# Attention tail by pairs of tiles, output projection from fp16 parts, a new engine order, and GpSimd converting the next group's mask first

## The chip, the cores and the metric

The program runs on all 8 cores of one Trainium2 chip, the same instructions on each. The metric is the device time of the slowest core in microseconds. A core has TensorE (PE; its weight loads are shown apart as PEld), VectorE (DVE), ScalarE (ACT), GpSimd (POOL) and the DMA queue of SyncE (SPq). Each engine works through its own list of instructions in order, and waits on semaphores that other engines or transfers count up.

## The reference

A gated cross-attention block and a product-key feed-forward block on 128 sequences of 64 rows with 128 features:

```
Q, K, V = layernorm(x) @ W_q.T, ctx @ W_k.T, ctx @ W_v.T      (16 heads of 8)
scores = Q K / sqrt(8) - slope_h * (q_pos - k_pos);  scores = -inf where mask == 0
e = exp(scores - max);  attn = e / (1 + sum(e))
x = x + tanh(g_xattn) * (attn V) @ W_o.T
x = x + tanh(g_ffn) * ffn(layernorm(x))                       (batch statistics over all rows, top-8 experts)
```

The feed-forward block needs the mean and variance over all rows of the second layernorm, so every core computes the attention of all 128 sequences, and the feed-forward part only for its own 16.

## The kernel before

The rows form T = 64 tiles of 128 rows (two sequences each); four tiles are a group, so there are NG = 16 groups. Three stages follow each other: a preparation of some 35 us, the attention loop over the tiles to about 290 us, and the feed-forward part to the end.

In the attention loop each engine has its own `step(k)`, called for k = 0 to T + 3, with g the group of k and s its place in it (0 to 3). For tile k, PE writes the mask term and the scores into PSUM banks 3 and 4 (`scores`), DVE takes the row maximum and subtracts it (`shifted_scores`), ACT takes the exponential, PE transposes the result (`probs_T`, one step later), ACT copies it to SBUF, and PE multiplies it with V (`values`, two steps later). The tail of a tile is then: DVE adds 1 to the sum of exponentials, takes the reciprocal and multiplies (`attended`), PE transposes the 128 x 128 result (`attn_turn`), ACT copies it (`attn_out`), PE multiplies it with W_o in fp32 (`attn_wo`), DVE adds it to X (`residual`), and the statistics of the new rows follow (`x2_stats`).

Once per group PE also makes Q, K and V of the group after next (`project_q`, `project_k`, `project_v`), and transposes the normalised rows of a later group (`x_turn`) and those of the second layernorm of an earlier one (`z_turn`). Q and K pass through DRAM: GpSimd makes their low halves (`q_low`, `k_low`), SyncE stores both halves (`q_to_dram`, `k_to_dram`) and loads them back in the layout of the scores with 13 transfers (`k_operands`, `q_operands`); `scores` of a group's first tile waits for all of them.

GpSimd runs one loop with an iteration per group. Iteration g of the kernel before holds, in this order: mean, variance and root for both layernorms (`ln_variance`, `ln_root`), the normalised rows of the second layernorm (`normalise_z(g - 2)`), `q_low(g + 2)`, half of `normalise_x(g + 3)`, `k_low(g + 2)`, the other half, the mask of group g + 1 turned from int32 into a bf16 term (`mask_term`), and the low half of the context (`c_low(g + 3)`). `ln_variance(g + 1)` waits for the statistics of the tiles up to 4g - 5 (`stat2_ok`), and `x_turn(g + 3)` on PE waits for the rows that `normalise_x(g + 3)` makes.

The mask comes in pieces of eight tiles, thus for two groups, into three slots. SyncE's list has the load of a piece in every second iteration, behind the two stores of that iteration:

```
if g + 2 < NG:
    q_to_dram(g + 2)
    k_to_dram(g + 2)
if g % 2 == 0 and g // 2 + 1 < T // XPIECE:
    load_mask(g // 2 + 1)
```

So the piece for groups g + 2 and g + 3 is issued, for even g, right behind `k_to_dram(g + 2)`, which itself waits for `k_low(g + 2)`.

Of the kernel before, what the change touches and what calls it, by code (L numbers as in the profile page):

```python
# [7 lines left out]
F16 = mybir.dt.float16  # L8
# [49 lines left out]
CTX_W_SCALE = 2.0 ** 6  # L58
K_SCALE = QK_SCALE / (CTX_SCALE * CTX_W_SCALE)
# [51 lines left out]
def gated_block(nc, x, ctx_T, kpos, mask_T, g_x, g_f, wq_T, wk_T, wv_T, wo_T, gamma, beta, w_ffn, keys_T,  # L111
# [10 lines left out]
    with es:  # L122
# [10 lines left out]
        idb = sb("idb", [P, P], BF16)  # L133
# [25 lines left out]
        ln_b = sb("ln_b", [P, 2 * G4])  # L159
        minus_half = sb("minus_half", [P, 1])  # L160
# [52 lines left out]
        den = carve([P, H])  # L213
        aT = carve([P, P])
# [13 lines left out]
        WvP = zcarve([P, 2, D], F16)  # L228

# [48 lines left out]
        attn_T, attn_T_sb, wo_ok, x2_ok = (sem(n) for n in ("attn_T", "attn_T_sb", "wo_ok", "x2_ok"))  # L278
# [187 lines left out]
        def _(pool):  # L466
            pool.memset(idf, 0.0).then_inc(ids, 1)
            pool.memset(idb, 0.0).then_inc(ids, 1)
            pool.memset(idh, 0.0).then_inc(ids, 1)
            pool.wait_ge(ids, 3)  # L470
            for m in (idf, idb, idh):
                pool.affine_select(out=m, in_=m, compare_op=ALU.not_equal, fill=1.0, base=0,
                                   pattern=[[-1, P]], channel_multiplier=1).then_inc(ids, 1)

            pool.memset(minus_half, -0.5).then_inc(ids, 1)
            for par in range(2):
                pool.memset(Qp[par].rearrange("p g c s t -> p (g c s t)").bitcast(F32), 0.0).then_inc(zeros, 1)
# [68 lines left out]
            def mask_term(g):  # L546
# [6 lines left out]
            pool.wait_ge(ids, 7)  # L553
# [23 lines left out]
            for g in range(NG + 1):  # L577
                if g >= 1:
# [114 lines left out]
        def _(act):  # L693
# [65 lines left out]
            def step(k):  # L759
                g, s = divmod(k - 1, G4)  # L760
# [3 lines left out]
                elif k <= T + G4:  # L764
                    if s == 0 and g + 2 < NG:
                        q_high(g + 2)
                    if s == 1 and g + 2 < NG:
                        k_high(g + 2)
                    if s == 2 and g + 2 < NG:
                        v_out(g + 2)  # L770
                    if s == 2 and g + 3 < NG:
                        c_high(g + 3)
                    if s == 3 and g + 3 < NG:
                        x_out(g + 3)
                    if s == 3 and g >= 2:
                        z_out(g - 2)
# [12 lines left out]
                if 3 <= k < T + 3:  # L789
                    attn_out(k - 3)  # L790
# [76 lines left out]
        def _(pe):  # L867
            pe.wait_ge(ids, 6)
# [33 lines left out]
            def z_turn(g, bank=1):  # L902
# [606 lines left out]
```

## Time and profile before

| | |
|---|---|
| time, median of 3 runs (lowest to highest) | 441.25 us (441.08 to 442.6) |
| the profiled execution: its own time | 437.88 us |
| its span on the slowest core, core 2 | 436.1 us |
| spans of the eight cores | 432.7 to 436.1 us |
| busy in the span: DVE, PE, ACT, POOL | 87%, 79%, 60%, 55% |
| attention loop in the span | about 35 to 290 us |

An instruction's row gives its start in the span, its duration, engine, line, operation and operands, and in brackets the idle time before it with what ended it. Instructions of one engine overlap a little, so what one of them takes from its engine is the distance to the next start; the prediction calls that its pitch.

### The profile page before, as it was taken

Reading aid. Unit: us, or ns where it says so; the run is one execution under the profiler, and the core shown is the slowest. Engines: PE = TensorE matmul, PEld = TensorE weight load, DVE = VectorE, ACT = ScalarE, POOL = GpSimd, SP = SyncE. Lnnn points to the kernel's source line nnn. Section 1 sums busy time; section 2 is a strip of 40 time slices with the busy share of each in tenths; the row PEclk is TensorE's granted clock in tenths of the full one; section 3 lists DMA queues with packets and bytes.
Section 4 is the critical chain, followed back from the end, with each engine's and each line's share of the span. In section 5 each row is a group of like instructions: output and inputs, shape, how many; then the busy total and the mean of one; then the engine's idle time right before and its main releaser. Section 6 shows DMA issues by size and latency. Waiting matters only on the chain.

```text
span 436.1 us, 15057 instructions; the slowest of 8 cores (432.7 to 436.1 us)
## 1 busy us (share of the span) xinstructions
PE 344.0 (79%) x5684; PEld 284.0 (65%) x5684; DVE 379.8 (87%) x1314; ACT 263.0 (60%) x561; POOL 238.0 (55%) x483
## 2 busy tenths in 40 slices
PE   0446899999999999999999998889992041659885
PEld 0223877877887887787787787778660041549875
DVE  5455989999999999999999899984699999999972
ACT  2154888989888888888888985563563011311110
POOL 5841658797798987777778746424114544100000
PEclk9865999999999999999999999996897555657669
DMA  6547753743743653843553435500000000000000
GB/s 159 144 109 194 201 134 100 203 116 101 210 103 90 197 150 89 206 124 112 139 125 104 120 104 129 164 3 1 2 1 1 1 1 2 2 3 3 15 14 26
DMA packets 54487, 40.33 MB, mean 92 GB/s; under 512 B 7440, under 2 KB 46352, under 8 KB 54416
## 3 DMA queue, kind: packets, MB, share of 16 engines
q1 hardware_dynamic: 54416, 39.38, 33.3%
q8 instruction: 46, 0.75, 0.8%
q14 instruction: 25, 0.20, 0.2%
HBM read 29.92 MB, written 9.18 MB: 90 GB/s over the span
## 4 chain that ended last, share of the span: by engine, by line
PE 37%; DVE 29%; ACT 18%; issue 9%; DMA 3%; POOL 2%; SPq 1%; ACTq 0%; DVEq 0%; POOLq 0%
PE PS L949 7%; PE PS L937 7%; ACT AR L787 6%; DVE AR L1393 5%; PE PS L961 4%; ACT AR L730 4%; DVE A L1323 4%; ACT AR L782 4%; PE PS L881 4%; PE PS L1104 3%; DVE AR L1238 3%; DVE AR L1261 3%; DVE AR L1380 3%; PE PS L921 2%; DVE AR L1349 2%
## 5 line engine op out<-in xcount | busy, mean ns | idle before, releaser
L782 ACT ACTIVATE AR<-PS 128x512 f32<-128x512 f32 x128 | 69.5, 596 | 38.1 <-PE PS L937 37.6
L1261 DVE TENSOR_REDUCE AR<-PS 128x16 f32<-128x1024 f32 x64 | 77.6, 1213 | 10.0 <-PE PS L927 10.0
L1238 DVE TENSOR_TENSOR AR<-PS,AR 128x512 f32<-128x512 f32 x128 | 82.5, 686 | 2.2
L949 PE MATMUL PS<-AR 128*64 128x18 f32 x2048 | 71.5, 212 | 12.8 <-ACT AR L782 6.4
L949 PEld LDWEIGHTS PS<-AR 128*64 128x64 f32 x2048 | 66.0, 138 | 17.8 <-ACT AR L782 11.0
L787 ACT ACTIVATE AR<-AR 128x512 f32<-128x512 f32 x128 | 73.7, 631 | 0.0
L937 PE MATMUL PS<-idf,AR 128*128 128x128 f32 x512 | 66.9, 274 | 0.0
L937 PEld LDWEIGHTS PS<-idf,AR 128*128 128x128 f32 x512 | 58.3, 142 | 0.1
L523 POOL TENSOR_SCALAR AR<-X,ln_mean,ln_rstd 128x128 f32<-128x128 f32 x112 | 49.3, 453 | 1.6
L1323 DVE TENSOR_TENSOR A<-AR,iota 128x4096 f16<-128x4096 f16 x16 | 36.9, 2310 | 0.0
L858 ACT ACTIVATE AR<-PS 128x512 f16<-128x512 f32 x16 | 9.4, 595 | 40.8 <-PE PS L1085 40.8
L961 PE MATMUL PS<-AR 128*128 128x128 f32 x128 | 31.5, 328 | 1.6 <-ACT AR L743 0.4
L927 PEld LDWEIGHTS PS<-AR 64*128 64x128 f16 x1024 | 27.9, 113 | 6.7 <-issue 0.5
L550 POOL TENSOR_SCALAR AR<-AR 128x512 bf16<-128x512 int32 x16 | 31.3, 1954 | 1.4
L921 PE MATMUL PS<-idb,AR 64*128 64x512 bf16 x128 | 26.7, 393 | 5.4 <-DMA AR<-q_d 4.7
L1058 PE MATMUL PS<-idh,planes 128*128 128x128 f16 x80 | 8.9, 312 | 26.9 <-POOL planes L657 16.8
L927 PE MATMUL PS<-AR 64*128 64x64 f16 x1024 | 28.5, 195 | 0.0
L1085 PEld LDWEIGHTS PS<-AR,A 64*128 64x128 f16 x1024 | 18.6, 114 | 15.1 <-DVE A L1323 13.1
L1085 PE MATMUL PS<-AR,A 64*128 64x16 f16 x1024 | 19.8, 176 | 10.7 <-DVE AR L1432 9.5
L506 POOL TENSOR_TENSOR ln_pow<-ln_var,minus_half 128x8 f32<-128x8 f32 (+1 forms) x18 | 26.9, 1493 | 1.4
L1058 PEld LDWEIGHTS PS<-idh,planes 128*128 128x128 f16 x80 | 8.4, 147 | 28.9 <-POOL planes L657 18.3
L889 PE MATMUL PS<-A 128*128 128x512 f16 x48 | 14.2, 409 | 14.5 <-DVE A L1210 11.5
(140 smaller groups left out, 756.3 us busy)
## 6 DMA issues: line engine op xcount, KB each, us to landing
AR<-k_d SPq DMA_DIRECT2D x96, 64.0 KB, 3.3
AR<-q_d SPq DMA_DIRECT2D x96, 64.0 KB, 3.7
X<-in_x SPq DMA_DIRECT2D x8, 512.0 KB, 6.8
AR<-in_ctx_T SPq DMA_DIRECT2D x16, 256.0 KB, 5.5
AR<-in_mask_T SPq DMA_DIRECT2D x8, 512.0 KB, 4.8
k_d<-AR SPq DMA_DIRECT2D x16, 256.0 KB, 2.5
q_d<-AR SPq DMA_DIRECT2D x16, 256.0 KB, 2.4
AR<-kpos_d SPq DMA_DIRECT2D x16, 128.0 KB, 4.9
```

Of the source, the lines that this page charges most:

```text
L523: pool.tensor_scalar(dst[:, t, :], X[:, G4 * g + t, :], ln_mean[:, n % 2, i:i + 1], ln_rstd[:, n % 2, i:i + 1], ALU.add, ALU.mult).then_in ...
L782: act.activation(e_sb[:, 512 * n:512 * n + 512], PS[:, 5 + n, :], ACT.Copy).then_inc(e_T_sb, 1)
L787: act.activation(e[:, 512 * n:512 * n + 512], e[:, 512 * n:512 * n + 512], ACT.Exp, scale=1.0 / SCORE).then_inc(probs, 1)
L921: pe.matmul(PS[:, 3 + n, :].rearrange("p (h k) -> p h k", k=S), mb[par][r, t], idb[r, r].unsqueeze(1).broadcast_to([64, HG, S]), start=Tru ...
L927: last = pe.matmul(PS[:, 3 + n, S * h:S * h + S], Qp[par][r, h].rearrange("p c s t -> p (c s) t")[:, :, t], Kp[par][r, h, t], start=False, ...
L937: last = pe.transpose(PS[:, 5 + n, c * P:c * P + P], E[i % 2][:, 2 * p:2 * p + 2, :].rearrange("p h k -> p (h k)"), idf)
L949: last = pe.matmul(PS[64 * c:64 * c + 64, 7, 18 * p:18 * p + 18], ET[i % 2][:, p, 64 * c:64 * c + 64], Vt[g % VBUFS][:, t, c, p], start=Tr ...
L961: pe.matmul(wo_place(i), aT, WoT, start=True, stop=True).then_inc(wo_ok, 1)
L1085: last = pe.matmul(PS[:, 2 * (n % RING) + a, 2 * LO * t:2 * LO * t + 2 * LO], A[r, n % A_SLOTS, u, :, k], Bm[p % 2].rearrange("p u c l k - ...
L1238: dve.tensor_tensor(E[i % 2][:, hs, :], PS[:, 3 + n, :].rearrange("p (h k) -> p h k", k=S), rows(smax[:, hs], S), ALU.subtract).then_inc(s ...
L1261: dve.tensor_reduce(smax, PS[:, 3:5, :].rearrange("p b (h k) -> p (b h) k", k=S), AX.X, ALU.max).then_inc(max_ok, 1)
L1323: dve.tensor_tensor(A[:, n % A_SLOTS], of_unit(hi16[:, p], gi).unsqueeze(2).broadcast_to(shape), iota.unsqueeze(1).broadcast_to(shape), AL ...
```

## The change

The tail now works on pairs of tiles. `values` writes both tiles of a pair side by side into one PSUM bank (bank 7 or 0 in turn), on top of ones that an extra matmul (`ones`, `idh`) puts into the columns of the sums, so that DVE no longer adds 1. `attended`, `attn_out` and `residual` handle 256 columns at once, in every second step. `attn_out` gives the fp16 high half of the transposed result, a new DVE operation `attn_low` its low half, and `attn_wo` multiplies fp16 halves with fp16 halves of W_o (`WoP`, made once by DVE before the loop): six 128 x 128 products for a pair in place of one fp32 product for each tile. The scale of the mask moves from GpSimd into the diagonal (`masked`) that PE multiplies with. The statistics of new rows (`x2_stats`) are taken for two tiles at a time, in steps s = 0 and s = 2. ACT's, PE's and DVE's steps are put in a new order, and so is GpSimd's iteration, which begins with `mask_term(g + 1)`. SyncE's list stays as it was.

```diff
         @block.gpsimd
...
-                pool.tensor_scalar(mb[g % 2], maskI[:, n % MASK_SLOTS, at:at + G4], 0.0, MASKED, ALU.is_equal,
-                                   ALU.mult).then_inc(mask_ok, 1)
+                pool.tensor_scalar(mb[g % 2], maskI[:, n % MASK_SLOTS, at:at + G4], 0.0, None, ALU.is_equal).then_inc(mask_ok, 1)
...
             for g in range(NG + 1):
+                if g + 1 < NG:
+                    mask_term(g + 1)
                 if g >= 1:
                     if g <= 2:
                         pool.wait_ge(xn_first, 4 * (g + 1))
                     ln_variance(g + 1)
                     ln_root(g + 1)
+                if g + 3 < NG:
+                    normalise_x(g + 3, range(G4))
+                    c_low(g + 3)
+                if g + 2 < NG:
+                    q_low(g + 2)
                 if g >= 2:
                     normalise_z(g - 2)
                 if g + 2 < NG:
-                    q_low(g + 2)
-                if g + 3 < NG:
-                    normalise_x(g + 3, range(0, 2))
-                if g + 2 < NG:
                     k_low(g + 2)
-                if g + 3 < NG:
-                    normalise_x(g + 3, range(2, G4))
-                if g + 1 < NG:
-                    mask_term(g + 1)
-                if g + 3 < NG:
-                    c_low(g + 3)
                 number_table(g)
...
         @block.scalar
...
-            def attn_out(i):
-                wait(act, attn_T, i + 1)
-                wait(act, wo_ok, i)
-                act.activation(aT, PS[:, 0, 0:P], ACT.Copy).then_inc(attn_T_sb, 1)
+            def attn_out(pr):
+                wait(act, attn_T, pr + 1)
+                wait(act, wo_ok, pr)
+                act.activation(aP[:, 0], PS[:, tail_bank(pr), 0:2 * P], ACT.Copy, scale=ATTN_SCALE).then_inc(attn_hi, 1)
...
         @block.tensor
...
+                if i % 2 == 0:
+                    wait(pe, x2_ok, i // 2 - 1)
+                    pe.matmul(PS[:, tail_bank(i // 2), 0:2 * (HD + 1) * H].rearrange("p (n e) -> p n e", e=HD + 1)[:, :, HD],
+                              idh, ones, start=True, stop=False, skip_group_check=True)
...
-            def attn_wo(i):
-                pe.wait_ge(attn_T_sb, i + 1)
-                wait(pe, x2_ok, i if i <= T - 4 else i - 1)
-                pe.matmul(wo_place(i), aT, WoT, start=True, stop=True).then_inc(wo_ok, 1)
+            def attn_wo(pr):
+                if pr == 0:
+                    pe.wait_ge(wkv_ok, 3)
+                pe.wait_ge(attn_lo, pr + 1)
+                for j in range(2):
+                    for of_a, of_w in PRODUCTS:
+                        last = pe.matmul(wo_place(pr)[:, P * j:P * j + P], aP[:, of_a, P * j:P * j + P], WoP[:, of_w],
+                                         start=(of_a, of_w) == PRODUCTS[0], stop=(of_a, of_w) == PRODUCTS[-1])
+                last.then_inc(wo_ok, 1)
...
-                if s == 3 and g + 3 < NG:
+                if s == 2 and g + 3 < NG:
                     pe.wait_ge(k_hi, g + 3)
                     x_turn(g + 3)
+                if s == 3 and g + 3 < NG:
+                    pe.wait_ge(v_sb, g + 3)
+                    project_q(g + 3)
...
         @block.vector
...
-            def attended(i):
-                dve.wait_ge(av_ok, i + 1)
-                o = PS[:, 7, 0:144].rearrange("p (h e) -> p h e", e=HD + 1)
-                dve.tensor_scalar(den, o[:, :, HD], 1.0, None, ALU.add).then_inc(den_ok, 1)
-                dve.wait_ge(den_ok, 2 * i + 1)
-                dve.reciprocal(den, den).then_inc(den_ok, 1)
-                dve.wait_ge(den_ok, 2 * i + 2)
-                wait(dve, attn_T, i - 1)
-                dve.tensor_tensor(attn[:, i % 2], o[:, :, 0:HD], rows(den, HD), ALU.mult).then_inc(attn_ok, 1)
...
+            def attended(pr):
+                dve.wait_ge(av_ok, 2 * pr + 2)
+                o = PS[:, tail_bank(pr), 0:2 * (HD + 1) * H].rearrange("p (t h e) -> p t h e", t=2, e=HD + 1)
+                dve.reciprocal(den, o[:, :, :, HD]).then_inc(den_ok, 1)
+                dve.wait_ge(den_ok, pr + 1)
+                wait(dve, attn_T, pr)
+                dve.tensor_tensor(attn, o[:, :, :, 0:HD], rows(den, HD), ALU.mult).then_inc(attn_ok, 1)
+
+            def attn_low(pr):
+                dve.wait_ge(attn_hi, pr + 1)
+                dve.scalar_tensor_tensor(aP[:, 1], PS[:, tail_bank(pr), 0:2 * P], ATTN_SCALE, aP[:, 0], ALU.mult,
+                                         ALU.subtract).then_inc(attn_lo, 1)
...
-                if 4 <= k < T:
-                    x2_stats(k - 4)
...
+                if s in (0, 2) and 6 <= k <= T:
+                    for i in (k - 6, k - 5):
+                        x2_stats(i)
```

GpSimd, kernel before, the middle of the loop: from the end of one iteration's root to the start of the next iteration. L523 are normalised rows (first z, then x in two halves), L536 is `q_low`, L540 `k_low`, L550 `mask_term`, L544 `c_low`, L489 the first instruction of `ln_variance`.

```order
L515 TENSOR_TENSOR ln_rstd<-ln_a,ln_pow 128x8 [waits ln_step]
L523 TENSOR_SCALAR AR<-X,ln_mean,ln_rstd 128x128 [waits z_T,ln_step]
L523 TENSOR_SCALAR AR<-X,ln_mean,ln_rstd 128x128 x3
L536 TENSOR_TENSOR AR<-AR 128x512 [waits q_hi]
L523 TENSOR_SCALAR AR<-X,ln_mean,ln_rstd 128x128 [waits x_T]
L523 TENSOR_SCALAR AR<-X,ln_mean,ln_rstd 128x128
L540 TENSOR_TENSOR AR<-AR 128x512 [waits k_hi]
L523 TENSOR_SCALAR AR<-X,ln_mean,ln_rstd 128x128 [waits x_T]
L523 TENSOR_SCALAR AR<-X,ln_mean,ln_rstd 128x128
L550 TENSOR_SCALAR AR<-AR 128x512 [waits scores_ok,in_m5]
L544 TENSOR_TENSOR A<-AR,A 128x512 [waits c_hi]
L489 TENSOR_TENSOR ln_mean<-ln_in 128x8 [waits stat2_ok,stat1_ok]
```

GpSimd, changed kernel, the same place. L531 are the rows (first x, then z), L552 is `c_low`, L544 `q_low`, L548 `k_low`, L558 `mask_term`, L497 the first instruction of `ln_variance`.

```order
L523 TENSOR_TENSOR ln_rstd<-ln_a,ln_pow 128x8 [waits ln_step]
L531 TENSOR_SCALAR AR<-X,ln_mean,ln_rstd 128x128 [waits x_T,ln_step]
L531 TENSOR_SCALAR AR<-X,ln_mean,ln_rstd 128x128 x3
L552 TENSOR_TENSOR A<-AR,A 128x512 [waits c_hi]
L544 TENSOR_TENSOR AR<-AR 128x512 [waits q_hi]
L531 TENSOR_SCALAR AR<-X,ln_mean,ln_rstd 128x128 [waits z_T]
L531 TENSOR_SCALAR AR<-X,ln_mean,ln_rstd 128x128 x3
L548 TENSOR_TENSOR AR<-AR 128x512 [waits k_hi]
L558 TENSOR_SCALAR AR<-AR 128x512 [waits scores_ok,in_m6]
L497 TENSOR_TENSOR ln_mean<-ln_in 128x8 [waits stat2_ok,stat1_ok]
```

`k_low` moved from the middle to the last place of the iteration, and `mask_term`, with its wait for a mask piece (in_m), stands between it and the next `ln_variance`.

SyncE, the changed kernel (the list is the same before), around one mask load. L379 is `k_to_dram`, L365 `load_mask`, L360 and L369 load x and the context, L389, L394 and L403 are the 13 operand loads.

```order
L379 DMA k_d<-AR 128x1024 [waits k_sb,qk_in0]
L365 DMA AR<-in_mask_T 128x1024 [waits mask_ok]
L360 DMA X<-in_x 128x8x128
L369 DMA AR<-in_ctx_T 128x512 [waits c_sb]
L389 DMA AR<-k_d 16x8x256 [waits k_wr,scores_ok]
L389 DMA AR<-k_d 16x8x256 x5
L394 DMA AR<-kpos_d 32x8x256
L403 DMA AR<-q_d 16x8x256 [waits q_wr]
L403 DMA AR<-q_d 16x8x256 x5
```

Nothing moved here: the mask load and the operand loads stay queued behind the store that waits for `k_low` (k_sb).

DVE, kernel before, steps s = 3 and s = 0 in a row. L1261 is the row maximum, L1238 the subtraction, L1254 `residual`, L1244, L1246 and L1249 `attended`, L1144 `x2_stats`, L1195 the statistics of z, L1138 those of x.

```order
L1261 TENSOR_REDUCE AR<-PS 128x16 [waits scores_ok]
L1238 TENSOR_TENSOR AR<-PS,AR 128x512 [waits e_T,max_ok]
L1238 TENSOR_TENSOR AR<-PS,AR 128x512
L1254 SCALAR_TENSOR_TENSOR X<-PS,gates,X 128x128 [waits wo_ok]
L1244 TENSOR_SCALAR AR<-PS 128x16 [waits av_ok]
L1246 RECIPROCAL AR<-AR 128x16 [waits den_ok]
L1249 TENSOR_TENSOR attn<-PS,AR 128x128 [waits attn_T,den_ok]
L1144 BN_STATS ln_in<-X 128x6 [waits x2_ok]
L1195 BN_STATS z_stats<-PS 128x6 [waits z_T]
L1261 TENSOR_REDUCE AR<-PS 128x16 [waits scores_ok]
```

DVE, changed kernel, steps s = 3 (from its maximum on) and s = 0. L1287 is the maximum, L1270 `attn_low`, L1257 the subtraction, L1276 `residual`, L1263 and L1266 `attended`, L1212 the statistics of z, L1161 `x2_stats`.

```order
L1287 TENSOR_REDUCE AR<-PS 128x16 [waits scores_ok]
L1270 SCALAR_TENSOR_TENSOR AR<-PS,AR 128x256 [waits attn_hi]
L1257 TENSOR_TENSOR AR<-PS,AR 128x512 [waits e_T,max_ok]
L1257 TENSOR_TENSOR AR<-PS,AR 128x512
L1276 SCALAR_TENSOR_TENSOR X<-PS,gates,X 128x256 [waits wo_ok]
L1263 RECIPROCAL AR<-PS 128x32 [waits av_ok]
L1266 TENSOR_TENSOR attn<-PS,AR 128x256 [waits attn_T,den_ok]
L1287 TENSOR_REDUCE AR<-PS 128x16 [waits scores_ok]
L1257 TENSOR_TENSOR AR<-PS,AR 128x512 [waits e_T,max_ok]
L1257 TENSOR_TENSOR AR<-PS,AR 128x512
L1212 BN_STATS z_stats<-PS 128x6 [waits z_T]
L1161 BN_STATS ln_in<-X 128x6 [waits x2_ok,var_ok]
```

The statistics that GpSimd's `ln_variance` waits for (L1144 before, L1161 now) moved from the end of step s = 3 to the end of step s = 0 of the next group, behind a maximum, two subtractions and the statistics of z.

## Rows read from the trace of the kernel before

**Rows 1.** Busy time per engine, 150 to 200 us (columns: PE, PEld, DVE, ACT, POOL, PEclk, DMA, GB/s)

```profile
150.00:200.00 50.00, 47.94 (x836) 40.37 (x833) 48.03 (x114) 43.73 (x97) 39.40 (x78) 1.00 0.52 143
```

**Rows 2.** PE in order of time, one group (start us, duration us, engine, line)

```profile
160.45 0.39 PE L921 MATMUL PS<-idb,AR 64*128 64x512 bf16 x2
...
162.17 0.49 PE L961 MATMUL PS<-AR 128*128 128x128 f32 x2
...
162.49 1.04 PE L937 MATMUL PS<-idf,AR 128*128 128x128 f32 x8
...
163.91 0.60 PE L876 MATMUL PS<-idf,AR 128*128 128x128 f32 x4
...
164.44 0.39 PE L921 MATMUL PS<-idb,AR 64*128 64x512 bf16 x2
...
165.52 1.11 PE L949 MATMUL PS<-AR 128*64 128x18 f32 x32 [0.42 <-ACT AR L782]
...
168.99 0.39 PE L921 MATMUL PS<-idb,AR 64*128 64x512 bf16 x2
...
175.79 0.83 PE L898 MATMUL PS<-A 128*128 128x128 f16 x12
...
176.56 0.39 PE L921 MATMUL PS<-idb,AR 64*128 64x512 bf16 x2
```

**Rows 3.** DVE in order of time, the same group

```profile
164.97 0.68 DVE L1195 BATCH_NORM_STATS2 z_stats<-PS 128x6 f32<-128x512 f32 x1
...
165.57 1.21 DVE L1261 TENSOR_REDUCE AR<-PS 128x16 f32<-128x1024 f32 x1
...
166.81 1.29 DVE L1238 TENSOR_TENSOR AR<-PS,AR 128x512 f32<-128x512 f32 x2
...
168.01 0.34 DVE L1254 SCALAR_TENSOR_TENSOR X<-PS,gates,X 128x128 f32<-128x128 f32 x1
...
168.27 0.17 DVE L1244 TENSOR_SCALAR AR<-PS 128x16 f32<-128x16 f32 x1
...
168.47 0.25 DVE L1246 RECIPROCAL AR<-AR 128x16 f32<-128x16 f32 x1
...
168.76 0.29 DVE L1249 TENSOR_TENSOR attn<-PS,AR 128x128 f32<-128x128 f32 x1
...
168.97 0.28 DVE L1144 BATCH_NORM_STATS2 ln_in<-X 128x6 f32<-128x128 f32 x1
...
169.68 1.23 DVE L1261 TENSOR_REDUCE AR<-PS 128x16 f32<-128x1024 f32 x1 [0.24 <-PE PS L927]
```

**Rows 4.** GpSimd in order of time, the same group

```profile
164.44 1.16 POOL L544 TENSOR_TENSOR A<-AR,A 128x512 f16<-128x512 f32 x1 [1.48 <-ACT AR L704]
...
165.56 0.21 POOL L489 TENSOR_TENSOR ln_mean<-ln_in 128x8 f32<-128x8 f32 x1
...
170.17 1.76 POOL L523 TENSOR_SCALAR AR<-X,ln_mean,ln_rstd 128x128 f32<-128x128 f32 x4
...
174.99 1.16 POOL L540 TENSOR_TENSOR AR<-AR 128x512 f16<-128x512 f32 x1 [1.07 <-ACT AR L710]
...
177.10 1.95 POOL L550 TENSOR_SCALAR AR<-AR 128x512 bf16<-128x512 int32 x1
```

**Rows 5.** SyncE's queue in order of time, from the same group on

```profile
176.22 0.33 SPq L372 DMA_DIRECT2D k_d<-AR  x1
176.60 1.12 SPq L358 DMA_DIRECT2D AR<-in_mask_T  x1
...
183.45 4.86 SPq L396 DMA_DIRECT2D AR<-q_d  x6
```

**Rows 6.** The mask load's line on core 2: issue to landing

```profile
DMA to landing us min/median/max: 3.9/4.4/5.9
```

**Rows 7.** The mask load's line on core 0: issue to landing

```profile
DMA to landing us min/median/max: 4.4/6.3/7.6
```

**Rows 8.** The line of q's operand loads, core 2, 60 to 250 us

```profile
DMA to landing us min/median/max: 2.3/4.1/5.8
```

More of the change, by code:

```diff
@@ L159, in gated_block @@
         ln_b = sb("ln_b", [P, 2 * G4])
+        ones = sb("ones", [P, 2 * H], F16)
         minus_half = sb("minus_half", [P, 1])
@@ L228, in gated_block @@
         WvP = zcarve([P, 2, D], F16)
+        WoP = zcarve([P, 2, D], F16)
         carve, at = carver(AR, WORDS)
@@ L763, in step @@
                     c_high(2)
[L764 to L772, printed above, removed]
[L773 to L776 removed]
+                if k == 1:
+                    q_high(2)
+                if s == 0 and 3 <= g + 2 < NG:
+                    q_high(g + 2)
+                if s == 1 and g >= 3:
+                    z_out(g - 3)
+                if s == 2 and g + 2 < NG:
+                    k_high(g + 2)
+                if s == 3 and g + 3 < NG:
+                    x_out(g + 3)
+                if s == 3 and g + 2 < NG:
+                    v_out(g + 2)
                 if 1 <= k <= T:
@@ L996, in step @@
                     pe.wait_ge(v_sb, 2)
-                if 2 <= k < T + 2:
+                    project_q(2)
+                if s == 0 and g >= 3:
+                    wait(pe, x_T_sb, min(NG, g + 3))
+                    z_turn(g - 3)
+                if s == 0 and 4 <= k < T + 3:
+                    attn_turn(k // 2 - 2)
+                if s != 0 and 2 <= k < T + 2:
                     values(k - 2)
-                if k == T + 2:
-                    attn_turn(k - 3)
-                if 4 <= k:
-                    attn_wo(k - 4)
                 if 1 <= k < T + 1:
                     probs_T(k - 1)
-                if 3 <= k < T + 2:
-                    attn_turn(k - 3)
+                if s == 0 and 2 <= k < T + 2:
+                    values(k - 2)
+                if s == 2 and 4 <= k < T + 3:
+                    attn_turn(k // 2 - 2)
+                if s in (1, 3) and 5 <= k:
+                    attn_wo((k - 5) // 2)
                 if k in (T, T + 1):
                     ffn_keys(k - T)
-                if s == 0 and g + 2 < NG:
+                if s == 1 and g + 2 < NG:
                     wait(pe, z_stat, g - 2)
                     wait(pe, z_sb, min(OG, g - 2))
-                    project_q(g + 2)
-                if s == 1 and g + 2 < NG:
                     project_k(g + 2)
@@ L1258, in step @@
                 g, s = divmod(k, G4)
+                if s == 3:
+                    for i in (k - 1, k):
+                        if i + 2 * XPIECE < T:
+                            x_stats(i + 2 * XPIECE)
                 if k < T:
@@ L1262, in step @@
                                       ALU.max).then_inc(max_ok, 1)
+                if s in (1, 3) and 5 <= k:
+                    attn_low(k // 2 - 2)
                 if k < T:
```

117 lines of the change are left out of this document (62 added, 55 removed).

## The prediction

> **What bounds the kernel now.** I read the busy times by stage first, then one group of the attention loop engine by engine, then the queue that feeds it. From 150 to 200 us DVE is busy for 48.0 of 50 us and PE for 47.9, at full granted clock [rows 1]: two engines without room, in lockstep. The reader should see in PE's list that a group takes 16.11 us (scores at 160.45 and 176.56) and that little of it is idle: 0.42 us for ACT's copy at 165.52, a few tenths elsewhere, 0.7 in all [rows 2]. DVE goes from one tile to the next with one gap of 0.24 us [rows 3]. GpSimd and SyncE's queue look idle enough, but they have dates to keep: the root of the layernorms starts 1.1 us after the scores of the group's first tile (165.56 against 164.44), the rows for PE's `x_turn` follow at 170.17, `k_low` ends at 176.15, the store of K starts at 176.22, the mask load at 176.60, and the last operand load is issued at 188.3 [rows 2, 4, 5]. All are early: the group that needs the operands starts its scores two groups after 164.44, at 196.7, and the mask loaded at 176.60 is read first an iteration after 177.10, some 16 us later.
>
> **The change, part by part.** Times below count from the scores of a group's first tile; a group with even number is "even".
>
> PE. A tile's `attn_wo` has a pitch of 0.32 us (162.17 to 162.49), 1.28 a group. Now it is two times six fp16 products; twelve of that shape take 0.77 (175.79 to 176.56) [rows 2]. Two matmuls of ones add some 0.14. PE saves about 0.37 a group: 16.11 less 0.7 idle less 0.37 is 15.0 us of work. With a few tenths of waiting I take 15.2 as PE's own pace.
>
> DVE. A tile's tail now costs 0.26 + 0.20 + 0.29 + 0.21 = 0.96 us (168.01 to 168.97), 1.92 a pair. For a pair I interpolate: 128 columns take 0.29 to 0.34, 512 take 0.69 (half of 1.29 with overlap), so 256 take 0.41 to 0.46, with pitches of 0.33 to 0.38 [rows 3]. Residual, multiplication and the new low part are 1.1, the reciprocal of 32 sums 0.25 to 0.4: 1.42 together, 0.5 less a pair, 1.0 a group. DVE too falls to about 15. ACT's copy is one for two at nearly the same sum. So the tail itself would let the loop run near 15.2.
>
> GpSimd's statistics. They come later. In step s = 0 DVE does the maximum (it can start 0.69 after the scores, as at 168.99 and 169.68), pitch 1.24, two subtractions 1.20, z statistics 0.60, two row statistics some 0.5 [rows 2, 3]: 4.2, and 4.3 for GpSimd's start, where it was 1.1.
>
> GpSimd's list. From there: variance and root 4.6 (165.56 to 170.17), four rows of x 1.75, `c_low` 1.15, `q_low` 1.15 (shape of `k_low`), four rows of z 1.75, `k_low` 1.15 [rows 4]: 11.55, so `k_low` ends at 15.85, where it was 11.7. What is queued behind it matters: SyncE's store of K, then the mask load, then the 13 operand loads.
>
> The mask. `mask_term` now stands directly behind `k_low` on GpSimd. In the iterations of odd groups it needs a piece whose load SyncE issues 0.45 us after `k_low` ends (176.15 to 176.60) [rows 4, 5]. The slack of 16 us is gone: GpSimd stands still until the piece lands, 4.4 us in the median on this core and 3.9 to 5.9 [rows 6], 6.3 on core 0 [rows 7]; two more cores lie near core 0, the other five near this one. Queued behind that wait on GpSimd are the variance and root, and the rows of `x_turn`, for which PE, in order, waits with everything else.
>
> What this makes of a pair of groups, from an even group's first scores: `k_low` ends at 15.85, the mask load starts at 16.3, lands at 20.7 (4.4), the conversion (1.95, as now [rows 4]) ends at 22.7, variance and root at 27.3, rows of x at 29.05. PE's `x_turn` takes 0.53 (163.91 to 164.44), and then comes step s = 3, about 3.85: the present step with `project_q` takes 4.55 (164.44 to 168.99), less 0.42 idle and some 0.3 for transposes that leave it and short waits [rows 2]. The next even group starts at 33.4. Two groups now take 32.2. PE left to itself would want that `x_turn` at 15.2 + 10.7 = 25.9 (its work up to the end of step s = 2's projections): it waits some 3 us there, or a part of it already at the odd group's first scores. So a pair costs 29.0 us plus the landing of the mask. The conversion loses one of its two operations; the same 512 columns with one operation cost `k_low` 1.16, so 1.2 to 1.95 bounds it. I take 1.95, the row of the same form.
>
> Rule against row: the mask load is read now about 16 us after its issue, and in the changed kernel at once [rows 4, 5]. The Trainium skill, page "DMA: Bandwidth & Descriptors", section "Rules for kernel authors", advises issuing a transfer early, computing, and waiting late, which speaks against this order. That page's section "Anatomy of one DMA — SWDGE (gpsimd) path" fits a transfer at 2.0 us plus its bytes at 436 GB/s, for transfers issued from GpSimd; for 512 KB an estimate is 3.2 us, and by it a pair would take 32.2 us, as now. This trace has 3.9 at the least, beside other loads in the queue, and the rows decide.
>
> The sum. Odd groups 3, 5, 7, 9 and 11 have both the wait and an `x_turn`: five pairs. (Group 1 meets it before the pace is set; group 13 has no `x_turn`.) With 4.4 us a pair is 1.2 longer, 6.0 in all; with core 0's 6.3 it is 3.1 longer, 15.5 in all. The metric is the slowest core, but which loads collide will shift with the new timing, so I take the middle, 5.3 us: 34.3 a pair, 2.1 longer, +10.5. The other six groups (0, 1, 12 to 15) can gain up to 16.1 - 15.2 = 0.9 each; I take half, -2.7. After the last scores the tail of a pair is longer than that of a tile by the low part (0.46), three wider operations (0.12 each) and a handover: +1.0. Together +8.8 us. WoP and the ones are made while DVE and GpSimd wait before the first scores, at no cost; without that cover 0.8 us. Profiled: 437.9 + 8.8 = 446.7; the median of the runs lies 3.4 higher, so 441.25 + 8.8 = 450.
>
> **The rivals.**
>
> The mask is no wait, and the operands of Q and K bind (faster). That holds if the piece lands in under 3.2 us, or sooner still if the conversion is short. Then the next path is `k_low` at 15.85, operand issues to 188.3, 12.1 after the store's (176.22), landing of the last 3.5 after that (4.1 from an issue of 0.6; 2.3 to 5.8) [rows 5, 8]: 31.5 for two groups, 0.35 a group under now. Ten groups 3.5, with the ends 1.7: 436. For it: nothing waits on a mask in this trace. Against it: no landing under 3.9. If this path were free as well, PE's pace of 15.2 would give 10 x 0.9 + 1.7, so 430.5; two paths would have to be short together, and I give that little.
>
> The wait is paid back in full (no change). With 3.9 us and a conversion of 1.2 a pair takes 32.15, the loop's middle costs nothing and the ends give 1.7: 439.5. For it: five cores near 4.4. Against: every slower core and every late landing counts.
>
> The pairs save nothing on DVE (the change doesn't do what it says): its sum stays at 16, but PE waits for `x_turn` beyond that, so the time stays near 450 to 453. This doesn't decide the sign.
>
> The wait at its long end: 6 to 7 us on the slowest core in every pair, 35 to 36: 456 to 460.
>
> **How the numbers follow.** Forecast, mask wait at 4.4 to 6.3: 445 to 455, chance 0.60. Long end: 0.08. No change: 0.15. Operands bind: 0.12; PE's pace: 0.05. Faster by over 0.5% (under 439.05; 2.2 us is about what a measurement of this kernel can tell): 0.17. Within 0.5%: 0.15. Slower: 0.68. The range from 437 to 457 leaves out most of the faster cases and a part of the long end, under 2 in 10.
>
> **What would show it.** GpSimd's `mask_term` idle for 4 to 6 us on a mask transfer in every second iteration, and not in the others; PE idle for 2 to 3 us before `x_turn`'s transposes in odd groups, released by GpSimd's rows; groups that alternate, pairs of 33 to 35.5 us; a DVE share well under 96% in mid-loop. In even groups the first scores should wait at most about 1 us for operands. Wrong would be: mask waits short or absent; `x_turn` without a wait; groups of one length below 16.1, which is one of the faster cases; or a stall that begins elsewhere, at ACT's copies or the V projection, which I hold to be covered.

## The result, and the profile of the changed kernel

The changed kernel takes 465.14 us (median of 4 runs, 460.91 to 466.63) against 441.16 us for the kernel before in the same runs (440.25 to 442.6): a ratio of 1.0555, 95% interval 1.0509 to 1.0602. It is slower by 24.0 us, where 8.8 were forecast. Sign and place were right; the size was far off, above the range and above the rival of the long end. Times are medians of all runs, while ratios leave out slow executions, in which one die shows a lower granted clock and a longer span, or which take over 1.5% more than the fastest of their kernel (three of eleven in e2, five of six in e5).

The page of the profiled execution (460.91 us; span 459.1 us on core 0, the slowest; 445.9 to 459.1 on the eight cores): the granted clock in 40 slices, then three groups with busy time, mean ns of one, and the idle time before them.

```profile
PEclk9999999959987997997997999999599555656779
...
L1287 DVE TENSOR_REDUCE AR<-PS 128x16 f32<-128x1024 f32 x64 | 78.0, 1219 | 40.4 <-PE PS L932 40.1
...
L558 POOL TENSOR_SCALAR AR<-AR 128x512 bf16<-128x512 int32 x16 | 24.3, 1519 | 38.6 <-DMA AR<-in_mask_T 38.5
...
L881 PE MATMUL PS<-idf,AR 128*128 128x128 f32 x64 | 12.7, 333 | 20.6 <-POOL AR L531 15.3
```

The stretch of [rows 1] on core 0 of the changed kernel, same columns:

```profile
150.00:200.00 50.00, 46.95 (x816) 39.75 (x817) 42.68 (x86) 40.64 (x86) 32.63 (x65) 0.93 0.46 127
```

DVE went from 48.0 busy of 50 us to 42.7, so it is no bound any more. PE's 46.95 us are not full work either: 816 matmuls where there were 836, at a granted clock of 0.93. GpSimd's `mask_term` (L558) stands idle 38.6 us for the mask, PE's `x_turn` (L881) 20.6 us, most of it for GpSimd's rows, and DVE's maximum (L1287) 40.4 us for PE's scores. The reader should not pass over the first line: the granted clock has slices of 5 to 8 tenths in mid-loop. The kernel before has 1.00 there [rows 1].

Where the 23.0 us between the two profiled spans lie (core 0 after, core 2 before; from the start of one group's first maximum to that of the next):

| | before | after | difference | forecast |
|---|---|---|---|---|
| start to first maximum | 36.6 | 35.6 | -1.0 | 0 |
| groups 3 to 12 (five pairs) | 161.0 | 187.3 | +26.2 | +10.5 |
| other groups, to the last maximum | 90.2 | 87.4 | -2.7 | -2.7 |
| last maximum to the end | 148.3 | 148.8 | +0.5 | +1.0 |

The groups 3 to 12 take 22.6, 15.35, 23.9, 15.3, 20.7, 15.35, 21.3, 15.3, 22.0, 15.35 us: they alternate, and a pair takes 37.5 us in the mean where 34.3 was forecast. The whole error is in that one line.

One pair step by step, on core 2, the core of [rows 2 to 5]. An even group's first scores start at 138.42. GpSimd first (columns as in [rows 4]):

```profile
142.80 0.21 POOL L497 TENSOR_TENSOR ln_mean<-ln_in 128x8 f32<-128x8 f32 x1 [3.29 <-DVE ln_in L1161]
...
153.06 1.16 POOL L548 TENSOR_TENSOR AR<-AR 128x512 f16<-128x512 f32 x1
158.87 1.52 POOL L558 TENSOR_SCALAR AR<-AR 128x512 bf16<-128x512 int32 x1 [4.65 <-DMA AR<-in_mask_T]
160.36 0.21 POOL L497 TENSOR_TENSOR ln_mean<-ln_in 128x8 f32<-128x8 f32 x1
...
164.95 1.74 POOL L531 TENSOR_SCALAR AR<-X,ln_mean,ln_rstd 128x128 f32<-128x128 f32 x4
```

SyncE's queue there, with the mask load behind the store of K as in [rows 5], and that line's landing on core 0, which answers to [rows 7]:

```profile
154.29 0.33 SPq L379 DMA_DIRECT2D k_d<-AR  x1
154.67 0.42 SPq L365 DMA_DIRECT2D AR<-in_mask_T  x1
```

```profile
DMA to landing us min/median/max: 4.2/5.6/6.5
```

And PE from the end of step s = 2 to the next even group (L926 are the first matmuls of a tile's scores, L957 `values`, L942 the transposes of the probabilities, L886 `project_q`):

```profile
163.62 0.83 PE L903 MATMUL PS<-A 128*128 128x128 f16 x12
167.11 0.60 PE L881 MATMUL PS<-idf,AR 128*128 128x128 f32 x4 [2.65 <-POOL AR L531]
167.64 0.39 PE L926 MATMUL PS<-masked,AR 64*128 64x512 bf16 x2
...
168.22 1.78 PE L957 MATMUL PS<-AR 128*64 128x18 f32 x32
169.93 1.97 PE L942 MATMUL PS<-idf,AR 128*128 128x128 f32 x8
...
172.33 2.02 PE L886 MATMUL PS<-AR 128*128 128x512 f32 x2
174.29 0.61 PE L926 MATMUL PS<-masked,AR 64*128 64x512 bf16 x2
```

Counted from 138.42, GpSimd's root starts at 4.4 (forecast 4.3), `k_low` ends at 15.8 (15.85), the mask load is issued at 16.25 (16.3), PE's `x_turn` ends at 29.2 (29.4 with this load's landing of some 4.2). Up to here these dates are within 0.2 us, the last of them with two differences that cancel: the conversion was 0.43 us shorter than taken, and `x_turn` began 0.42 us after the end of its rows (166.69). Then step s = 3 takes 6.65 us, from 167.64 to 174.29, where 3.85 was forecast. No instruction is added and none waits: `values` takes 1.78 us where [rows 2] have 1.11 for the same 32 products, and `project_q` 2.02 where it takes 1.08 in e3 below. The granted clock in pieces of this stretch (columns of [rows 1]):

```profile
164.45:167.11 2.66, 0.01 (x2) 0.14 (x2) 0.90 (x5) 1.86 (x5) 2.47 (x7) 1.00 0.66 149
167.11:168.20 1.09, 1.09 (x22) 0.79 (x21) 0.00 (x0) 0.46 (x1) 1.09 (x2) 1.00 0.05 16
168.20:174.29 6.09, 6.09 (x55) 4.46 (x50) 3.92 (x7) 3.85 (x9) 5.06 (x7) 0.52 0.39 130
174.29:175.20 0.91, 0.91 (x19) 0.60 (x18) 0.00 (x0) 0.81 (x2) 0.00 (x0) 0.50 0.13 50
175.20:178.00 2.80, 2.80 (x53) 2.60 (x47) 2.60 (x4) 1.61 (x4) 0.00 (x0) 1.00 0.31 92
```

PE stood still for 2.7 us; about a microsecond after it began again the clock fell from 1.00 to 0.5, the lower of its two levels (1.2 in place of 2.4 GHz), and stayed there for 7 us. The wait of 2.7 us cost as much again. Over groups 3 to 12 the eight cores spent 20 to 41 us at the lower level, core 0 the most; in the kernel before no core spent any.

### The profile page after: what moved, and what is told of

It is laid out like the page before. It is cut to its first block, busy times and chain, and to the rows that moved or that the text cites. A ratio compares the mean times of both kernels' runs of the same rounds, so it can differ in the third digit from the quotient of the medians.

```text
span 459.1 us, 14857 instructions; the slowest of 8 cores (445.9 to 459.1 us)
## 1 busy us (share of the span) xinstructions
PE 360.3 (78%) x5780; PEld 294.0 (64%) x5780; DVE 367.1 (80%) x1189; ACT 260.1 (57%) x529; POOL 230.2 (50%) x484
## 3 DMA queue, kind: packets, MB, share of 16 engines
q1 hardware_dynamic: 54416, 39.38, 32.2%
## 4 chain that ended last, share of the span: by engine, by line
DVE 28%; PE 25%; POOL 23%; issue 16%; DMA 3%; SPq 2%; ACT 2%; POOLq 0%; DVEq 0%; ACTq 0%
POOL AR L531 6%; DVE A L1355 5%; DVE AR L1425 4%; PE PS L942 4%; POOL ln_pow L514 4%; PE PS L957 4%; PE PS L886 3%; DVE AR L1412 3%; DVE AR L1287 2%; PE PS L1121 2%; POOL AR L558 2%; PE PS L881 2%; DVE AR L1381 2%; DVE AR L1257 2%; PE PS L926 2%
## 5 line engine op out<-in xcount | busy, mean ns | idle before, releaser
L1287 DVE TENSOR_REDUCE AR<-PS 128x16 f32<-128x1024 f32 x64 | 78.0, 1219 | 40.4 <-PE PS L932 40.1
L1257 DVE TENSOR_TENSOR AR<-PS,AR 128x512 f32<-128x512 f32 x128 | 82.2, 684 | 1.2
L942 PE MATMUL PS<-idf,AR 128*128 128x128 f32 x512 | 74.8, 293 | 3.0 <-issue 3.0
L957 PE MATMUL PS<-AR 128*64 128x18 f32 x2048 | 75.2, 217 | 0.0
L957 PEld LDWEIGHTS PS<-AR 128*64 128x64 f32 x2048 | 68.8, 144 | 4.3
L942 PEld LDWEIGHTS PS<-idf,AR 128*128 128x128 f32 x512 | 60.1, 149 | 4.8 <-issue 3.3
L531 POOL TENSOR_SCALAR AR<-X,ln_mean,ln_rstd 128x128 f32<-128x128 f32 x112 | 49.3, 457 | 1.6
L558 POOL TENSOR_SCALAR AR<-AR 128x512 bf16<-128x512 int32 x16 | 24.3, 1519 | 38.6 <-DMA AR<-in_mask_T 38.5
L932 PEld LDWEIGHTS PS<-AR 64*128 64x128 f16 x1024 | 29.1, 115 | 7.3 <-issue 1.9
L926 PE MATMUL PS<-masked,AR 64*128 64x512 bf16 x128 | 29.0, 411 | 4.9 <-DMA AR<-q_d 4.1
L497 POOL TENSOR_TENSOR ln_mean<-ln_in 128x8 f32<-128x8 f32 (+1 forms) x18 | 3.9, 218 | 57.3 <-DVE ln_in L1161 48.4
L932 PE MATMUL PS<-AR 64*128 64x64 f16 x1024 | 30.4, 200 | 0.0
L881 PE MATMUL PS<-idf,AR 128*128 128x128 f32 x64 | 12.7, 333 | 20.6 <-POOL AR L531 15.3
L1102 PE MATMUL PS<-AR,A 64*128 64x16 f16 x1024 | 19.8, 176 | 10.5 <-DVE AR L1464 9.3
L926 PEld LDWEIGHTS PS<-masked,AR 64*128 64x128 bf16 x128 | 6.9, 94 | 32.0 <-issue 16.0
```

What stands on the lines that cost most here:

```text
L531: pool.tensor_scalar(dst[:, t, :], X[:, G4 * g + t, :], ln_mean[:, n % 2, i:i + 1], ln_rstd[:, n % 2, i:i + 1], ALU.add, ALU.mult).then_in ...
L926: pe.matmul(PS[:, 3 + n, :].rearrange("p (h k) -> p h k", k=S), mb[par][r, t], masked[r, r].unsqueeze(1).broadcast_to([64, HG, S]), start= ...
L932: last = pe.matmul(PS[:, 3 + n, S * h:S * h + S], Qp[par][r, h].rearrange("p c s t -> p (c s) t")[:, :, t], Kp[par][r, h, t], start=False, ...
L942: last = pe.transpose(PS[:, 5 + n, c * P:c * P + P], E[i % 2][:, 2 * p:2 * p + 2, :].rearrange("p h k -> p (h k)"), idf)
L957: last = pe.matmul(PS[64 * c:64 * c + 64, tail_bank(i // 2), at + 18 * p:at + 18 * p + 18], ET[i % 2][:, p, 64 * c:64 * c + 64], Vt[g % VB ...
L1102: last = pe.matmul(PS[:, 2 * (n % RING) + a, 2 * LO * t:2 * LO * t + 2 * LO], A[r, n % A_SLOTS, u, :, k], Bm[p % 2].rearrange("p u c l k - ...
```

## The experiments

The theory: GpSimd's wait for the mask makes PE wait at `x_turn`, and the lower clock that follows doubles the price. Its rivals: the new order of the other engines costs it; the landing of the mask costs by itself, wherever the wait stands; the clock's fall costs nothing that would not be lost anyway. All edits are to the changed kernel, but for one.

**e1: the mask load at the start of SyncE's iteration.**

```diff
@@ SyncE, for g in range(NG)
+    if g % 2 == 0 and g // 2 + 1 < T // XPIECE:
+        load_mask(g // 2 + 1)
     if g + 3 < NG:
         load_ctx(g + 3)
...
-    if g % 2 == 0 and g // 2 + 1 < T // XPIECE:
-        load_mask(g // 2 + 1)
```

> The changed kernel with one move: SyncE issues the mask load of an even iteration at that iteration's start, some 15 us ahead of the store of K behind which it stood. Theory A (the load's place behind the store that waits for k_low, together with mask_term at the head of GpSimd's list, is what made the kernel slower): GpSimd no longer waits on a mask transfer, no 3 us gap before x_turn in odd groups, a pair of groups takes 31 to 32 us instead of 36 to 38, and the time is 436 us (432 to 441). Theory B (the work by pairs or the late row statistics cost the time by themselves, and the mask wait only fills idle time): the time stays above 455 us.

Measured: 437.2 us, ratio 0.9922 (0.9883 to 0.9961). One load issued earlier gives back 28 us and passes the kernel before by 0.8%. GpSimd's wait for the mask and PE's for `x_turn` are gone, most groups take 15.3 us, odd and even. What is left are single late groups, and the slowest core changes from one execution to the next; on core 4, the slowest of the profiled one, a group takes 19.45 us. Its first scores and the operand loads ahead of them:

```profile
132.96 0.39 PE L926 MATMUL PS<-masked,AR 64*128 64x512 bf16 x2 [3.10 <-DMA AR<-q_d]
```

```profile
121.76 8.29 SPq L403 DMA_DIRECT2D AR<-q_d  x6
```

Six operand loads of q took 8.29 us to issue (4.86 in [rows 5]). So the second path of the prediction, `k_low` and the operands, is what binds next.

**e3: the same wait, but PE kept at work.** In the odd groups from 3 on, PE makes 34 fp16 products of no use (128 x 128, some 2 us) where it would stand still. GpSimd and the mask are as in the changed kernel.

```diff
     if s == 2 and g + 3 < NG:
         pe.wait_ge(k_hi, g + 3)
+        if g % 2 == 1 and g >= 3:
+            for _ in range(34):
+                pe.matmul(PS[:, 2, 0:P], idh, idh, start=True, stop=True)
         x_turn(g + 3)
```

> The changed kernel, with 34 extra fp16 128 x 128 matmuls (0.064 us each at full clock, 2.2 us) on PE in odd groups from 3 on, in front of x_turn's wait, into a bank that x_turn then overwrites; all waits stay. Theory C (after the 3 us without work PE's granted clock is halved, and the next step takes 6.7 us instead of 3.9): the gap is filled, the clock stays, about 2.7 us a pair come back, five pairs: 450 to 454 us. Rival (the long step after the gap is long because ACT or DVE run late): no gain, 463 us or more.

Measured: 447.71 us, ratio 1.0152 (1.0093 to 1.0211), a little less than the 450 to 454 expected. Work added to PE makes the kernel 17 us faster. An odd group on core 1:

```profile
161.09 2.07 PE L1041 MATMUL PS<-idh 128*128 128x128 f16 x34 [0.36 <-ACT AR L714]
163.80 0.66 PE L881 MATMUL PS<-idf,AR 128*128 128x128 f32 x4 [0.64 <-POOL AR L531]
164.38 0.39 PE L926 MATMUL PS<-masked,AR 64*128 64x512 bf16 x2
...
164.97 1.11 PE L957 MATMUL PS<-AR 128*64 128x18 f32 x32
...
167.28 1.08 PE L886 MATMUL PS<-AR 128*128 128x512 f32 x2
168.29 0.39 PE L926 MATMUL PS<-masked,AR 64*128 64x512 bf16 x2
```

```profile
POOL AR L558 <- DMA AR<-in_mask_T: 27.0, 6, 5.5
```

GpSimd still waits for the mask (27.0 us in six waits), and PE could begin no earlier, but step s = 3 takes 3.91 us (164.38 to 168.29), in all five odd groups, and `values` is back at 1.11. Pairs take 32.7 to 33.8 us on this core and 33.4 in the mean of all eight, the forecast's value for a landing of 4.4 us, and the time falls to 447.7, beside the forecast of 450. The granted clock is 1.00 through groups 3 to 12 on every core. Those groups together became 13.6 us shorter in the mean of the eight cores, 11.0 us of it in the odd groups' step s = 3. The clock is the missing term.

**e2: the statistics of the newest rows at the head of step s = 0 on DVE.** This starts GpSimd's root earlier and leaves the mask load where it is.

```diff
+    if s == 0:
+        wait(dve, var_ok, min(g + 1, NG + 1))
+    if s == 0 and 6 <= k <= T:
+        for i in (k - 6, k - 5):
+            x2_stats(i)
... (maximum, subtractions, statistics of z)
-    if s == 0:
-        wait(dve, var_ok, min(g + 1, NG + 1))
-    if s in (0, 2) and 6 <= k <= T:
+    if s == 2 and 6 <= k <= T:
```

> The changed kernel with one move on DVE: the statistics of the two newest rows are taken at the head of step s = 0, in front of the row maximum, instead of at its end; the mask load stays where it is. Theory A in its two-part form (the mask wait does harm only because GpSimd's chain starts 2.9 us later than it could): GpSimd still waits some 4 us for the mask in odd groups, but the rows for x_turn are ready at about 25.5 us of a pair, before PE asks for them at 25.9; time 432 to 441 us. If the mask wait alone is the cause, whatever the statistics do: above 455 us.

Measured: 445.74 us, ratio 1.0093 (1.0051 to 1.0134): 19 us better than the change, some 5 worse than the upper end expected. Two rows of GpSimd on core 1, whose span is 432.7 us:

```profile
150.77 1.52 POOL L558 TENSOR_SCALAR AR<-AR 128x512 bf16<-128x512 int32 x1 [5.26 <-DMA AR<-in_mask_T]
...
174.05 1.17 POOL L552 TENSOR_TENSOR A<-AR,A 128x512 f16<-128x512 f32 x1 [2.09 <-ACT AR L708]
```

The wait for the mask is as long as before, but ends earlier for PE: `x_turn` waits 0.9 to 1.7 us, and in three of the five odd groups on this core step s = 3 stays at 3.9; in the other two the clock still falls and it takes 5.5. The gain was also cut by a wait that I had not seen: GpSimd's `c_low` (L552) now comes before ACT has made its half (6.4 us in five waits), and holds up `k_low` and all that is queued behind it. e9 below moves `c_low` alone and confirms it.

**e4: the kernel before, with `mask_term` at the head of GpSimd's iteration** (the one part of the change alone).

```diff
     for g in range(NG + 1):
+        if g + 1 < NG:
+            mask_term(g + 1)
         if g >= 1:
...
-        if g + 1 < NG:
-            mask_term(g + 1)
```

> The kernel before with one move: GpSimd's mask_term(g + 1) stands at the head of its iteration, nothing else changes. Theory A: in that list k_low is followed by two rows of x and c_low, so that the mask load, issued right behind k_low's store, is nearly landed when GpSimd asks for it; and the chain has 3 us of slack to x_turn: 439 to 444 us. Rival (the mask at the head is harmful by itself): slower by 2% or more, 450 us and above.

Measured: 443.34 us, ratio 1.0052 (1.0019 to 1.0085). The same wait, in a kernel whose `k_low` ends some 3 us earlier in an even group (12.0 to 14.5 us after its first scores on core 4) and is followed by two rows of x and `c_low`, is short; core 4 again:

```profile
POOL AR L550 <- DMA AR<-in_mask_T: 5.7, 4, 2.6
```

and the groups from 3 to 12 there take 15.9 to 16.45 us, where they took 16.1. On core 1, the slowest, two groups take 18.2 and 17.55. `mask_term` in front costs half a per cent in this list, far less than in the changed kernel, where `k_low` is later and `mask_term` stands directly behind it.

**e6: the mask load one place later, behind the load of x.**

```diff
-        load_mask(g // 2 + 1)
         if g // 2 + 3 < T // XPIECE:
             load_x(g // 2 + 3)
+        load_mask(g // 2 + 1)
```

> The changed kernel with the mask load behind the load of x on SyncE, in the four even iterations from 2 on that have one: the mask is issued 0.5 us later and shares the transfers with 512 KB more ahead of it, so that GpSimd waits an estimated 1.5 to 3 us longer in those odd groups. Theory: each of them becomes longer by the same amount, one for one: 471 to 477 us against 465. Rival (the wait is covered and the odd groups are long for another reason): no change, 462 to 467 us.

Measured: 479.13 us, ratio 1.0857 (1.0777 to 1.0938), 14 us over the changed kernel, a little more than expected. On core 0 the wait and what follows it:

```profile
POOL AR L558 <- DMA AR<-in_mask_T: 48.1, 7, 9.5
...
PE PS L881 <- POOL AR L531: 29.7, 10, 6.6
```

GpSimd's wait grew from 32.2 to 48.1 us in this loop, PE's at `x_turn` from 15.3 to 29.7: nearly one for one. A later mask is late for everyone, and step s = 3 is at 6.9 to 7.15 us behind waits of 3.6 to 6.6 us, no slower than in the changed kernel: the clock's price is paid about once for a gap, not by its length.

**e5: e1 and e2 together**, to take away both paths.

> The changed kernel with both moves: the mask load at the iteration's start on SyncE, and the two newest rows' statistics at the head of step s = 0 on DVE. With the mask load alone moved the groups took 15.3 us, PE's own pace, but single groups waited 2 to 4 us for the operands of Q and K (one of 19.45 us on core 4, the slowest). Theory: the operand path was at its edge, since k_low ends at 15.8 us; with the statistics early it ends 2 to 3 us sooner, so these waits go, all groups take 15.3 us on all cores, and the time is 428 to 433 us. Rival (operand loads are slow by themselves on one core, wherever the chain starts, or the earlier statistics lengthen DVE's step): 436 us or more.

Measured: 435.45 us (median of 6 runs, 426.16 to 438.62, without an interval; the kernel before 440.78), above the 428 to 433 expected. The lowest run shows what is there to be had, the median that it is not reached. On core 0 groups 4 to 12 take 15.2 us, with PE busy for 49.96 of 50 us, but groups 2 and 3 take 20.5 and 17.2:

```profile
POOL A L552 <- ACT AR L708: 22.0, 9, 8.4
...
PE PS L926 <- DMA AR<-q_d: 8.7, 3, 4.9
```

The wait of e2 is back and longer (6.4 us in five waits on core 0 of e2): `c_low` stands 22 us for ACT in nine waits, `k_low` is late behind it, and with it the operands.

**e7: e5 with `c_low` behind `k_low`.**

```diff
     if g + 3 < NG:
         normalise_x(g + 3, range(G4))
-        c_low(g + 3)
...
     if g + 2 < NG:
         k_low(g + 2)
+    if g + 3 < NG:
+        c_low(g + 3)
```

> The changed kernel with three edits: mask load at the start of SyncE's iteration, statistics of the newest rows at the head of step s = 0, and c_low moved behind k_low on GpSimd, so that its wait for ACT's high half of the context delays no store. Theory: the single late groups that are left in the runs with an early mask load (17 to 20 us, released by operands of q) come from stores that start late; with k_low ending some 12 us after a group's first scores (root 1.1 + 4.6, two times four rows 3.5, q_low and k_low 2.3) instead of 14 to 16, the operands land before they are needed, every group takes 15.2 us on every core, and the time is 424 to 430 us. Rival: the operand transfers are slow by themselves (up to 8 us for the issue of six, whenever they start), the late groups stay, and the time is 434 us or more.

Measured: 428.36 us (427.44 to 432.62 in 6 runs), ratio 0.9748 (0.9699 to 0.9797), faster than both kernels. On core 0, the slowest:

```profile
100.00:150.00 50.00, 49.98 (x923) 42.07 (x924) 48.18 (x93) 45.66 (x96) 44.35 (x85) 1.00 0.58 152
```

```profile
155.14 1.17 POOL L548 TENSOR_TENSOR AR<-AR 128x512 f16<-128x512 f32 x1
156.26 1.17 POOL L552 TENSOR_TENSOR A<-AR,A 128x512 f16<-128x512 f32 x1
157.41 1.52 POOL L558 TENSOR_SCALAR AR<-AR 128x512 bf16<-128x512 int32 x1
161.17 0.21 POOL L497 TENSOR_TENSOR ln_mean<-ln_in 128x8 f32<-128x8 f32 x1 [2.25 <-DVE ln_in L1162]
```

PE is busy for 49.98 of 50 us at full clock, twelve groups in a row take 15.2 us, `k_low` ends 11.3 us after its group's first scores, and in the stretch shown GpSimd waits for nothing but DVE's statistics. No core waits for operands in groups 2 to 13, where e1 had such waits on five cores and e5 on all. Six loads of q still take up to 6.3 us to issue (6.5 in the kernel before), so the late operands of e1 and e5 came from late stores in the main, not from slow transfers.

**e8 and e9: e7 without the early statistics, and without the early mask load.**

> The changed kernel with two of the three edits of the kernel before this one: mask load at the start of SyncE's iteration and c_low behind k_low; the statistics stay where the change put them. Theory: what is left to decide is the date of k_low. GpSimd's root starts 4.3 us after a group's first scores, k_low ends 14.7 after them (15.85 less c_low's 1.15), and with 0.45 to the first operand issue, 12.1 of issues and 3.5 of landing the operands come at 30.75, against 30.4 for two groups at PE's own pace: single groups wait by up to a few us, so 430 to 437 us, slower than the 428 with all three edits. Rival: only the two loads' order matters (c_low and the mask), the statistics' date is free, and the time is 426 to 429 us.

> The changed kernel with the other pair of edits: statistics at the head of step s = 0 and c_low behind k_low; the mask load stays where it is, behind the store of K. Theory: k_low ends some 12 us after an even group's first scores, the mask is issued at 12.4 and lands at 17 to 18, is converted by 19, root and rows of x follow at 25.3, against 25.9 at which PE wants x_turn at its own pace. GpSimd still waits 4 to 6 us for the mask in every second iteration, but PE does not, or by less than 1 us, so TensorE's clock stays up; what is left are late operands of odd groups, whose k_low ends at 29.4. So 430 to 438 us, far below the changed kernel. Rival: the wait for the mask costs by itself wherever it stands, and the time stays at 445 us (that of the statistics alone) or more.

Measured: 433.59 us for e8 (ratio 0.9838, 0.9782 to 0.9895) and 434.82 for e9 (0.9877, 0.9827 to 0.9926). Compared by the ratios to the kernel before, as e7 ran on another chip, the early statistics are worth some 4 us beside the other two edits (the intervals of e8 and e7 touch) and the early mask load some 6. The place of `c_low` can be read from pairs that differ in it alone: e9 against e2, 0.9877 against 1.0093, some 9.5 us; e8 against e1, 0.9838 against 0.9922, some 4 (intervals that touch as well). In e8 `k_low` ends 14.7 us after its group's first scores, as expected, and single groups on six of the eight cores wait for operands. In e9 the mask is waited for as long as ever, and PE hardly feels it; core 5, the slowest:

```profile
POOL AR L558 <- DMA AR<-in_mask_T: 28.5, 6, 6.7
...
PE PS L882 <- POOL AR L531: 5.7, 5, 1.7
```

28.5 us of waiting on GpSimd leave 5.7 on PE, in waits of at most 1.7 us, and the granted clock is 1.00 from 100 to 200 us. Over the eight cores PE spends 0 to 3.4 us of groups 3 to 12 at the lower level, where it was 20 to 41. The rival by which the wait costs wherever it stands is refuted.

## Why the prediction was right and wrong

**What bounds the loop, and PE's and DVE's own pace.** Right. Without waits a group takes 15.2 us (e7), the pace that was forecast; even groups take 15.3 in the changed kernel. DVE's pair tail came to 0.33 + 0.40 + 0.38 + 0.34 = 1.45 us by its pitches on core 2, against 1.42.

**GpSimd's list and the wait for the mask.** Right up to the end of `x_turn`, as the pair above shows, in part because two small errors cancel there. The conversion took 1.52 us, between its bounds of 1.2 and 1.95 and 0.43 under the value taken; the landing on core 0, 5.6 in the median, stood in for the middle of 5.3.

One stall began where the prediction held it to be covered, at ACT's copies. In group 3 of cores 0, 3 and 5 PE stopped first at the transposes of the probabilities, as ACT stood behind a copy of the context; core 0:

```profile
91.87 0.63 ACT L707 ACTIVATE A<-AR 128x512 f16<-128x512 f32 x1 [3.07 <-DMA AR<-in_ctx_T]
...
93.46 0.90 PE L942 MATMUL PS<-idf,AR 128*128 128x128 f32 x3 [3.02 <-issue]
...
96.09 1.09 PE L881 MATMUL PS<-idf,AR 128*128 128x128 f32 x4
```

That load of the context is issued behind the mask's and x's, after the same late store, and landed 9.3 us after its issue. It moved the gap forward in the group and hardly lengthened it on core 0, as the rows for `x_turn` ended at 95.94 in any case.

**Step s = 3 after the wait.** This is the step that failed: "and then comes step s = 3, about 3.85", worked out from the present step, [rows 2], where PE hardly stands still and the clock is 1.00 [rows 1]. In the changed kernel it follows a gap of 2.8 to 4.7 us, and on core 0 it took 6.4, 7.15, 6.2, 7.0 and 7.0 us in the five odd groups: 14.3 us more than 3.9 each. With `x_turn` itself at about 1.0 us in three of them (0.56 in even groups), 1.3 us, that is 15.6 of the 15.7 us by which the five pairs exceed +10.5; that nothing is left over owes something to luck, as the shorter conversion and the later start of `x_turn` cancel. e3 takes the gap away and leaves the wait, and the time falls to 447.7. The sum assumed that a wait costs its length; on PE it cost nearly twice that.

**The slowest core.** The prediction took the middle of two landings for the slowest core. The cores of one execution spread from 445.9 to 459.1 us, where it was 432.7 to 436.1, and the slowest is core 0, 7, 6 and 2 in the four runs. The clock has a part in that spread, and not all of it: in groups 3 to 12, which take 176.2 to 187.3 us by core, the lengthened steps s = 3 add 8.2 to 14.3; in e3, where the clock does not fall, the cores still spread from 434.3 to 447.8. The profiled execution is the shortest of the four; the median lies 4 us over it.

**The rivals.** "The wait is paid back" and "operands bind" did not occur in the changed kernel; the second is what e1 uncovered. Its 437.2 us beside the 436 worked out are partly luck: the operands came late in single groups, not a little in each. "PE's pace", 430.5, is what e7 reaches (428.4), with three edits more. "The pairs save nothing" is refuted by the 15.2. The long end, 456 to 460, assumed landings of 6 to 7 us; the time went beyond it with landings of 5.6.

## What to carry to other kernels

When an in-order engine is given a wait of some microseconds ahead of TensorE, price what TensorE does after the wait too, at both levels of its clock; here 2.7 us of standing still were followed by 2.8 us lost at the lower level. Before putting a consumer in front of a loop, look where its load is issued: this one stood behind a store that the same change had made later, and one load issued earlier was worth 28 us. After each wait taken away, read the list of waits again: the operands, then `c_low`, were next. The mask load alone brought the pairs of tiles 0.8% under the kernel before, two edits 1.2 to 1.6, all three 2.5.

## What the runs showed of the hardware that was not expected

The granted clock can fall after PE's gap is over: in the pair above it was 1.00 for the 2.7 us without work and the 1.1 us that follow, then 0.52 for 6.1 us. Over the eight cores of the changed kernel it fell in 35 of the 40 odd groups from 3 to 11, between 1.8 us before PE began again and 2.3 us after, and stayed low for 3.4 to 10.3 us. The Trainium skill, page "TensorE: Matmul & The Clock Gate", section "HAM oscillation — how this bites in real kernels", describes a kernel whose TensorE waits for a transfer in each turn of its loop and pays for the lower clock in each turn; the five odd groups of core 0 agree, and e3 shows filling the gap to be a cure here.

The length of the gap alone does not tell whether the clock falls. On core 1 of e2, step s = 3 took 5.5 us after waits of `x_turn` of 1.50 and 1.68 us, and 3.9 after one of 1.49; on core 6 of the changed kernel it took 3.9 after waits of 2.32 and 2.39 us; and in e1 the scores after a wait of 3.10 us for q ran at the full clock (0.39 us), which stayed at 1.00 for the 7 us that followed. What decides it beside the length stays open: no run here varied it.

Operand loads that look slow can be loads that start late. In e1 the issue of six operand loads of q took 8.29 us once, but it took up to 6.5 us in the kernel before and 6.3 in e7 too, and there no group from 2 to 13 waits for them. On core 0 from group 3 on these loads start 2.9 to 5.9 us after a group's first scores in e7, and 6.8 to 10.1 in e1.
